# Layer norm of the group after next in other units of VectorE's program, ScalarE's bank copies ahead of the unit's exponentials: first attention of a two-layer cross-attention kernel

## The chip, the cores and the metric

The kernel runs on one core of one Trainium2 chip. The metric is the time of one execution on the device in microseconds (us); less is better. Engines are named as in the profile: PE (TensorE, matmuls and transposes), PEld (its weight loads), DVE (VectorE), ACT (ScalarE), POOL (GpSimd), SP (SyncE, which here only issues DMAs; SPq is its queue).

## The reference

Two layers, each a cross-attention and a feed-forward, over x (64 batches x 128 rows x 128) and ctx (64 x 77 x 128). The change touches only the first cross-attention:

```python
x = x + xattn0(layernorm(x), ctx, ctx, Wq, bq, Wk, bk, Wv, bv, Wo, bo)
# xattn0: 16 heads of 8 columns
q, k, v = heads(queries @ Wq + bq), heads(keys @ Wk + bk), heads(values @ Wv + bv)
w = softmax(q @ k.T / sqrt(128))
out = merge_heads(w @ v) @ Wo + bo
# layernorm(x) = (x - mean) / sqrt(var + 1e-5) over the last axis
```

## The kernel before

The whole program is four stages (first attention, first feed-forward, second attention, experts). The first attention, function attention0, fills the span up to about 425 us. It goes over 16 groups of GB = 4 batches. A group has UNITS = 8 units: a unit is one batch and one half of its 16 heads. All engines run hand-written orders, one step per group; steps are paired in a hardware loop, with the first and the last ones written out. Engines meet at semaphores only, and each engine's instructions run strictly in their order. In step g, unit u of the main chain is:

- PE: scores of unit u + 2 into a_psS (`scores`, L682), transposes of the probabilities of u into a_psT (`transpose_probs`, L692), weighted values of unit u - 1 into a_psO (`weigh`, L707).
- DVE: `shift` of unit u + 2 (row maxima L438, subtraction L442), and every second unit `divide` (reciprocal L452, product a_o L454).
- ACT: `keep_pT` (a_probsT, L586) and `exponentials` of unit u + 2 (a_probs, L578).

Into the same step g is laid the preparation of group g + 1 and the end of group g - 1, all through the single PSUM bank a_psM:

- keys: PE `keys` (L643), ACT `keep_kh` (L565), DVE `rest_of_keys` (a_kl, L422; the value split in two parts kh and kl). SP stores both parts to DRAM (k_parts) and loads them back spread over partitions (a_kfour). When that has landed, POOL builds the block-diagonal key tile of each batch (`spread_keys`, a_kbd, L335), four instructions per group. `scores` of batch b waits for instruction b.
- queries: PE `transpose_x` of the normalised rows (L632), ACT `keep_xT`, PE `queries` (L637), ACT `keep_qh` (L558), DVE `rest_of_queries` (a_ql, L430), SP through q_parts to a_qfour.
- values: PE `project_values` (L651), ACT `keep_vals` (L571), PE `values` in units 5 to 7 (L664, L668), DVE `keep_values` (a_vx, L411): parts 0 and 1 in units 6 and 7, part 2 in unit 0 of the next step.
- end of group g - 1: PE `transpose_o` (L714), ACT `keep_oT` (a_oT, L592), PE `project` (L720), DVE `residual` (L462).
- layer norm, for a group: DVE `stats_of` (L389 and L395), POOL `norm` (variance plus epsilon L320, power L322), DVE `normalise` (a_xn, L402, one instruction per batch), POOL `add_bo` (L326).

Before the change, the layer norm of group g + 2 goes so. `stats_of` is in unit 5 of step g, `normalise` for batches 0 and 1 at the end of unit 7, and for 2 and 3 in unit 0 of step g + 1, just behind `rest_of_keys`. POOL runs `add_bo`, a_kbd of batches 0 and 1, `norm`, a_kbd of batches 2 and 3. `weigh` of unit 6 waits for the `divide` of unit 6; `keys` waits for `keep_values` part 2.

Of the kernel before, what the change touches and what calls it, by code (L numbers as in the profile page):

```python
# [25 lines left out]
GB = 4  # L26
G = B // GB
# [4 lines left out]
UNITS = 2 * GB  # L32
# [20 lines left out]
def hold(engine, sem, value, passed):  # L53

    engine.wait_ge(sem, value)  # L55
    engine.sem_inc(passed)  # L56
# [70 lines left out]
def attention0(nc, sem, x, ctxT, X, xg, pack, par, P, halves, epsilons, passed, W1r):  # L127
# [10 lines left out]
    with ExitStack() as stack:  # L138
# [101 lines left out]
        with nc.Block() as block:  # L240
            @block.sync
            def _(sp):
                def load(g, p, before):
                    if before is not None:
                        hold(sp, x_in[p], 16 * before, passed)
                        hold(sp, ctx_in[p], 16 * before, passed)
                        hold(sp, vals_done, g - 1, passed)
                    sp.dma_start(xg(g), x[bass.ds(g * GB, GB)].rearrange("b p d -> p b d")).then_inc(x_in[p], 16)
                    sp.dma_start(ctx[:, p], ctxT[:, bass.ds(g * GB, GB), :]).then_inc(ctx_in[p], 16)

                def spread_k(g, p):

                    sp.wait_ge(kh_done, g + 1)
                    sp.dma_start(k_parts[p, 0], kh[:].bitcast(F32)).then_inc(k_out, 16)
                    sp.wait_ge(kl_done, g + 1)
                    sp.dma_start(k_parts[p, 1], kl[:].bitcast(F32)).then_inc(k_out, 16)
                    hold(sp, k_out, 32 * g + 32, passed)
                    if later(g, 1):
                        hold(sp, k_four, 64 * g, passed)
                        hold(sp, kbd_done, GB * g, passed)  # L260
                    for r in range(4):
                        sp.dma_start(k4[32 * r:32 * r + 32],
                                     k_parts[p, r % 2].rearrange("(j i) c -> i j c", j=QUADS)).then_inc(k_four, 16)

                def spread_q(g, p):

                    sp.wait_ge(qh_done, g + 1)
                    sp.dma_start(q_parts[p, 0], qh[:].bitcast(F32)).then_inc(q_out, 16)
                    sp.wait_ge(ql_done, g + 1)
                    sp.dma_start(q_parts[p, 1], ql[:].bitcast(F32)).then_inc(q_out, 16)  # L270
                    hold(sp, q_out, 32 * g + 32, passed)
                    if later(g, 1):
                        hold(sp, q_four[0], 64 * g, passed)
                        hold(sp, q_four[1], 64 * g, passed)
                    if later(g, 2):
                        hold(sp, s_done, UNITS * (g - 1), passed)
                    for part in range(2):
                        at, end = part * GB * S // 2, (part + 1) * GB * S // 2
                        for r in range(4):
                            sp.dma_start(q4[p][32 * r:32 * r + 32, :, at:end].bitcast(F32),  # L280
                                         q_parts[p, r // 2][:, at:end].rearrange("(j i) c -> i j c", j=QUADS)
                                         ).then_inc(q_four[part], 16)

                load(0, 0, None)
                sp.dma_start(par[:, 0:FIRST_COLS], pack[:, 0:FIRST_COLS]).then_inc(params_in, 16)
                load(1, 1, None)
                sp.dma_start(par[:, FIRST_COLS:], pack[:, FIRST_COLS:]).then_inc(later_params_in, 16)

                def step(g, p, before):
                    spread_k(g, p)  # L290
                    spread_q(g, p)
                    if before is not None:
                        load(g + 2, p, before)
                step(0, 0, 1)
                step(1, 1, 1)
                with sp.Fori(1, G // 2 - 1) as h:
                    step(2 * h, 0, h + 1)
                    step(2 * h + 1, 1, h + 1)
                step(G - 2, 0, None)
                step(G - 1, 1, None)  # L300
                for p in range(2):
                    sp.wait_ge(x_in[p], 16 * (G // 2))
                    sp.wait_ge(ctx_in[p], 16 * (G // 2))
                sp.wait_ge(later_params_in, 16)
                sp.wait_ge(k_four, 64 * G)
                for part in range(2):
                    sp.wait_ge(q_four[part], 64 * G)

            @block.gpsimd
            def _(pool):  # L310
# [39 lines left out]
                def step(g, p, after_next=True):  # L350

                    add_bo(g + 1)
                    spread_keys(g + 1, 1 - p, (0, 1))
                    if after_next:
                        norm(g + 2)
                    spread_keys(g + 1, 1 - p, (2, 3))

                step(0, 0)
                with pool.Fori(0, G // 2 - 2) as h:
# [17 lines left out]
            def _(dve):  # L377
# [121 lines left out]
                def step(g, p, again, prev=True, nxt=True, after_next=True):  # L499

                    for u in range(UNITS):
                        if prev and u == 0:
                            keep_values(g, p, 2)
                        if nxt and u >= UNITS - 2:
                            keep_values(g + 1, 1 - p, u - UNITS + 2)
                        if u < UNITS - 2:
                            shift(g, u + 2)
                        elif nxt:
                            shift(g + 1, u + 2 - UNITS)
                        if prev and u == 4:  # L510
                            residual(g - 1)
                        if nxt and u == 0:
                            rest_of_keys(g + 1)
                            if prev:
                                normalise(g + 1, (2, 3))
                        if u % 2 == 0 and (prev or u):
                            divide(g if u else g - 1, p if u else 1 - p, (u // 2 - 1) % GB)
                        if nxt and not prev and u == 1:
                            normalise(1, range(GB))
                        if nxt and u == (2 if prev else 3):  # L520
                            rest_of_queries(g + 1)
                        if nxt and after_next and u == 5:
                            stats_of(g + 2, p, again)
                        if nxt and after_next and u == UNITS - 1:
                            normalise(g + 2, (0, 1))
                        if not prev and u == 5:
                            set_ones(1)
                        if not nxt and u == 2:
                            sum_weights()
                        if not nxt and u == 5:  # L530
                            halve_means()
                        if not nxt and u in (5, 6):
                            mark_weights(u - 5)
# [12 lines left out]
            def _(act):  # L546
# [56 lines left out]
                def step(g, p, prev=True, nxt=True):  # L603

                    for u in range(UNITS):
                        if nxt and u == 5:
                            keep_vals(g + 1)
                        if prev and u == 4:
                            keep_oT(g - 1)
                        keep_pT(g, u)  # L610
                        if nxt:
                            if u == 0:
                                keep_kh(g + 1)
                            if u == (1 if prev else 2):
                                keep_xT(g + 1)
                            if u == (2 if prev else 3):
                                keep_qh(g + 1)
                        if u < UNITS - 2:
                            exponentials(g, u + 2)
                        elif nxt:  # L620
                            exponentials(g + 1, u + 2 - UNITS)
# [4 lines left out]
            def _(pe):  # L626
# [111 lines left out]
                def step(g, p, again_next, prev=True, nxt=True):  # L738

                    for u in range(UNITS):  # L740
# [4 lines left out]
                        if not prev and u == UNITS - 1:  # L745
                            pe.wait_ge(ones_set, 2 * CH)
                        transpose_probs(g, u)
                        if nxt and u == 0:
                            keys(g + 1, 1 - p, again_next)
                        if nxt and u == (1 if prev else 2):  # L750
                            pe.wait_ge(kl_done, g + 2)
                            transpose_x(g + 1)
                        if nxt and u == (2 if prev else 3):
                            queries(g + 1)
                        if prev and u == 4:
# [6 lines left out]
                        if u:  # L762
                            weigh(g, p, u - 1)
                        elif prev:
                            weigh(g - 1, 1 - p, UNITS - 1)
                        if prev and u == 3:
                            if nxt:
                                pe.wait_ge(ql_done, g + 2)
# [1144 lines left out]
```

## Time and profile before

| what | value |
|---|---|
| median of 3 runs | 1097.94 us (1092.19 to 1100.43) |
| the profiled execution's own time | 1097.63 us |
| its span, first to last instruction | 1095.9 us |
| busy share PE / DVE / POOL / ACT | 84% / 63% / 57% / 48% |
| mean granted TensorE clock (1 is full) | 0.903 over the span, 1.00 from 100 to 400 us |
| one step of the first attention, from 100 to 380 us | 24.77 us |

The last line is the distance between two successive `keys` of PE. The shares are means over four stages with different limits, so the rows below are taken from the first attention alone. There the steps repeat to within some hundredths of a microsecond, and one of them, from 207 to 232 us, stands for thirteen. A row's start and duration are read as a place on a common clock: where an instruction begins a few hundredths after another engine's row ends, that is what released it.

### The profile page before, as it was taken

Reading aid. Unit: us, or ns where it says so; the run is one execution under the profiler, and the core shown is the slowest. Engines: PE = TensorE matmul, PEld = TensorE weight load, DVE = VectorE, ACT = ScalarE, POOL = GpSimd, SP = SyncE. Lnnn points to the kernel's source line nnn. Section 1 sums busy time; section 2 is a strip of 40 time slices with the busy share of each in tenths; the row PEclk is TensorE's granted clock in tenths of the full one; section 3 lists DMA queues with packets and bytes.
Section 4 is the critical chain, followed back from the end, with each engine's and each line's share of the span. In section 5 each row is a group of like instructions: output and inputs, shape, how many; then the busy total and the mean of one; then the engine's idle time right before and its main releaser. Section 6 shows DMA issues by size and latency. Waiting matters only on the chain. (4 is left out here: it accounts for less than half of the span.)

```text
span 1095.9 us, 23787 instructions
## 1 busy us (share of the span) xinstructions
PE 925.1 (84%) x6274; PEld 815.3 (74%) x6274; DVE 694.7 (63%) x2352; ACT 530.2 (48%) x1052; POOL 627.0 (57%) x495
## 2 busy tenths in 40 slices
PE   3999999899998996999789888872399999899981
PEld 2888888888888895899556566552399999798981
DVE  3778888878888886776377667665145445344440
ACT  1545555555555553555244545441255555455540
POOL 4644444544454434433125777777387878787776
PEclk9799999999999997999767878775699999999996
DMA  6443444445443323000102322222254555454443
GB/s 196 112 109 108 119 119 128 118 129 129 116 107 107 104 82 141 33 0 1 59 16 65 90 74 74 80 70 75 62 71 65 70 70 68 58 66 60 64 56 29
DMA packets 105128, 90.49 MB, mean 83 GB/s; under 512 B 11425, under 2 KB 97442, under 8 KB 104930
## 3 DMA queue, kind: packets, MB, share of 16 engines
q1 hardware_dynamic: 80002, 71.43, 24.0%
q0 software_dynamic: 24960, 18.11, 12.4%
q10 hardware_dynamic: 128, 0.53, 0.2%
q8 instruction: 14, 0.23, 0.1%
q14 instruction: 24, 0.20, 0.1%
HBM read 54.44 MB, written 37.85 MB: 84 GB/s over the span
## 5 line engine op out<-in xcount | busy, mean ns | idle before, releaser
L1704 POOL DMA_INDIRECT out<-d_y,d_numbers x144 | 233.3, 1620 | 74.6 <-issue 39.6
L335 POOL TENSOR_TENSOR a_kbd<-a_kfour,par 128x1232 fp32r<-128x1232 f32 x64 | 143.8, 2268 | 92.6 <-DMA a_kfour<-k_parts 92.6
L707 PEld LDWEIGHTS a_psO<-a_vx,a_probsT 128*128 128x128 f32 x1280 | 157.8, 194 | 18.0 <-issue 13.4
L1770 ACT ACTIVATE d_hT<-d_psU,d_w 128x256 f32<-128x256 f32 x288 | 130.6, 474 | 81.2 <-PE d_psU L1810 77.0
L707 PE MATMUL a_psO<-a_vx,a_probsT 128*128 128x72 f32 x1280 | 163.2, 275 | 3.1 <-DVE a_o L454 3.1
L1810 PE MATMUL d_psU<-d_xT,d_w 128*128 128x256 f32 x576 | 152.7, 389 | 10.5 <-DVE d_w L1726 8.5
L1819 PEld LDWEIGHTS d_psY<-d_w,d_hT 128*128 128x128 f32 x1152 | 152.5, 193 | 7.6
L1228 POOL DMA_INDIRECT rows<-c_drow,c_slot x128 | 124.3, 971 | 50.8 <-issue 34.7
L1819 PE MATMUL d_psY<-d_w,d_hT 128*128 128x128 f32 x1152 | 153.0, 276 | 0.0
L578 ACT ACTIVATE a_probs<-a_shifted 128x616 f32<-128x616 f32 x128 | 91.8, 717 | 88.3 <-DVE a_shifted L442 85.8
L1810 PEld LDWEIGHTS d_psU<-d_xT,d_w 128*128 128x128 f32 x576 | 100.1, 193 | 21.8 <-issue 11.4
L438 DVE TENSOR_REDUCE a_most<-a_psS 128x8 f32<-128x616 f32 x128 | 101.4, 792 | 20.9 <-PE a_psS L682 20.8
L586 ACT COPY a_probsT<-a_psT 128x640 f32<-128x640 f32 x128 | 88.2, 689 | 50.2 <-PE a_psT L692 48.8
L442 DVE TENSOR_TENSOR a_shifted<-a_psS,a_most 128x616 f32<-128x616 f32 x128 | 102.3, 799 | 6.6
L692 PE MATMUL a_psT<-par,a_probs 128*128 128x128 f32 x640 | 93.7, 278 | 0.0
L1726 DVE COPY d_w<-W 128x1156 f32 x72 | 59.5, 827 | 44.7 <-issue 44.4
L1734 DVE TENSOR_TENSOR d_yb<-d_psY,d_w 128x256 f32<-128x256 f32 x72 | 30.5, 423 | 85.2 <-PE d_psY L1819 85.0
L682 PE MATMUL a_psS<-a_kbd,a_qfour 128*128 128x308 f32 x256 | 71.6, 363 | 11.1 <-DMA a_qfour<-q_parts 7.5
L692 PEld LDWEIGHTS a_psT<-par,a_probs 128*128 128x128 f32 x640 | 79.8, 143 | 0.5 <-ACT a_probs L578 0.2
L970 PEld LDWEIGHTS b_psY<-par,b_hT 128*128 128x128 f32 x512 | 66.5, 191 | 5.4
L970 PE MATMUL b_psY<-par,b_hT 128*128 128x128 f32 x512 | 66.9, 274 | 0.0
L928 ACT ACTIVATE b_hT<-b_psU,par 128x512 f32<-128x512 f32 x64 | 44.0, 688 | 40.2 <-PE b_psU L962 39.9
(200 smaller groups left out, 1533.9 us busy)
## 6 DMA issues: line engine op xcount, KB each, us to landing
a_qfour<-q_parts SPq DMA_DIRECT2D x128, 128.0 KB, 3.0
a_kfour<-k_parts SPq DMA_DIRECT2D x64, 154.0 KB, 3.2
d_xt<-rows SPq DMA_DIRECT2D x72, 130.0 KB, 2.2
W<-weights SPq DMA_DIRECT2D x8, 578.0 KB, 7.9
X<-x_in SPq DMA_DIRECT2D x16, 256.0 KB, 3.3
q_parts<-a_qh SPq DMA_DIRECT2D x16, 256.0 KB, 3.0
q_parts<-a_ql SPq DMA_DIRECT2D x16, 256.0 KB, 2.0
out<-X SPq DMA_DIRECT2D x16, 256.0 KB
```

The lines of the kernel that those rows point to most:

```text
L335: nc.gpsimd.tensor_tensor(kbd[p][:, b].rearrange("p j (h k) -> p j h k", k=KEYS), k4[:, :, b * KEYS:(b + 1) * KEYS].unsqueeze(2).to_broadc ...
L438: nc.vector.tensor_reduce(most[u % 2][:], scores, AX_X, ALU.max).then_inc(max_done, 1)
L442: nc.vector.tensor_tensor(shifted[u % 2][:].rearrange("p (a h k) -> p a h k", a=2, k=KEYS), scores, most[u % 2][:].rearrange("p (a h) -> p ...
L578: nc.scalar.activation(probs[u % 2][:, 0:HH * KEYS], shifted[u % 2][:], ACT.Exp, scale=SCALE).then_inc(exp_done, 1)
L692: last = nc.tensor.transpose(psT[:, c * 128:(c + 1) * 128], probs[u % 2][:, c * 128:(c + 1) * 128], P("ident"))
L707: last = mm(psO[:, half * 128:half * 128 + VALUES], probsT[u % 2][:, c * 128:(c + 1) * 128], vx[p][:, c, 2 * b + half, 0:VALUES], start=c ...
L970: last = mm(psY[p][:, b * D:(b + 1) * D], hT[p][:, c, b * S:(b + 1) * S], P("W2T")[:, c * D:(c + 1) * D], start=c == 0, stop=c == FC - 1)
L1228: nc.gpsimd.indirect_dma_start(rows, bass.IndirectOffsetOnAxis(ap=slot[p][:, j, b:b + 1], axis=0), drow[p][j][:, b, :], None).then_inc(sen ...
L1704: nc.gpsimd.indirect_dma_start(out, bass.IndirectOffsetOnAxis(ap=numbers[k][:, j:j + 1].bitcast(U32), axis=0), y[k][:, j, :], None, comput ...
L1770: nc.scalar.activation(hT[k % 2][:, c, :], psU[c][:, 0:TT], ACT.Gelu, bias=w[k][:, 2 * FF + c:2 * FF + c + 1]).then_inc(gelu_done, 1)
L1810: mm(psU[c][:, 0:TT], w[(k + ahead) % 4][:, c * 128:(c + 1) * 128], xT[(k + ahead) % 2][:], start=True, stop=True).then_inc(up_done, 1)
L1819: done = mm(psY[k % 2][:, j * D:(j + 1) * D], hT[k % 2][:, c, j * 128:(j + 1) * 128], w[k][:, FF + c * D:FF + (c + 1) * D], start=c == 0, ...
```

## The change

It reorders instructions on all five engines in the first attention; nothing is computed differently, and the number of compute instructions stays.

- DVE: `rest_of_keys` moves from the end of unit 0 to the head of unit 1, `rest_of_queries` from the end of unit 2 to the head of unit 3. `stats_of` moves from unit 5 to the end of unit 2, `normalise` of all four batches to the end of unit 5.
- POOL: `norm` now stands ahead of all four a_kbd instructions.
- ACT: `keep_oT` moves from ahead of `keep_pT` in unit 4 to behind it in unit 3, ahead of that unit's exponentials; `keep_vals` from ahead of `keep_pT` in unit 5 to behind it in unit 4.
- PE: `keys` and `transpose_x` now stand behind `weigh` of their unit instead of ahead of it.
- SP: the load of x runs one group further ahead than before (group g + 3 behind group g's queries); the load of ctx stays.

```diff
 SP
-                load(0, 0, None)
+                load_x(0, 0, None)
+                load_ctx(0, 0, None)
...
+                load_x(2, 0, 1)
+                def step(g, p, before, x_before):
                     spread_k(g, p)
                     spread_q(g, p)
                     if before is not None:
-                        load(g + 2, p, before)
+                        load_ctx(g + 2, p, before)
+                    if x_before is not None:
+                        load_x(g + 3, 1 - p, x_before)
 POOL
                     add_bo(g + 1)
-                    spread_keys(g + 1, 1 - p, (0, 1))
                     if after_next:
                         norm(g + 2)
-                    spread_keys(g + 1, 1 - p, (2, 3))
+                    spread_keys(g + 1, 1 - p, range(GB))
 DVE
                         if prev and u == 0:
                             keep_values(g, p, 2)
+                        if nxt and u == 1:
+                            rest_of_keys(g + 1)
+                        if nxt and u == (3 if prev else 4):
+                            rest_of_queries(g + 1)
...
-                        if nxt and u == 0:
-                            rest_of_keys(g + 1)
-                            if prev:
-                                normalise(g + 1, (2, 3))
...
-                        if nxt and u == (2 if prev else 3):
-                            rest_of_queries(g + 1)
+                        if nxt and after_next and u == 2:
+                            stats_of(g + 2, p, again)
                         if nxt and after_next and u == 5:
-                            stats_of(g + 2, p, again)
-                        if nxt and after_next and u == UNITS - 1:
-                            normalise(g + 2, (0, 1))
+                            normalise(g + 2, range(GB))
 ACT
-                        if nxt and u == 5:
-                            keep_vals(g + 1)
-                        if prev and u == 4:
-                            keep_oT(g - 1)
                         keep_pT(g, u)
...
+                            if u == 4:
+                                keep_vals(g + 1)
+                        if prev and u == 3:
+                            keep_oT(g - 1)
 PE
                         transpose_probs(g, u)
-                        if nxt and u == 0:
-                            keys(g + 1, 1 - p, again_next)
-                        if nxt and u == (1 if prev else 2):
-                            pe.wait_ge(kl_done, g + 2)
-                            transpose_x(g + 1)
...
                             weigh(g - 1, 1 - p, UNITS - 1)
+                        if nxt and u == 0:
+                            keys(g + 1, 1 - p, again_next)
+                        if nxt and u == (1 if prev else 2):
+                            pe.wait_ge(kl_done, g + 2)
+                            transpose_x(g + 1)
```

The rows of the program follow, from the step that is written out behind the loop (it holds what a step in the loop holds). Line numbers of the changed kernel are 8 to 10 higher. First DVE, the units 5 to 7 before: the pair L438, L442 is a `shift`, a_vx is `keep_values`, a_rden and a_o are the `divide`.

```order
L438 TENSOR_REDUCE a_most<-a_psS 128x8
L442 TENSOR_TENSOR a_shifted<-a_psS,a_most 128x616
L389 BN_STATS a_stats<-X 128x6 x4
L395 BN_AGGR a_mv<-a_stats 128x2 x4
L411 TENSOR_TENSOR a_vx<-a_psM,par 128x8x3x8 x2
L438 TENSOR_REDUCE a_most<-a_psS 128x8
L442 TENSOR_TENSOR a_shifted<-a_psS,a_most 128x616
L452 RECIPROCAL a_rden<-a_psO 128x16
L454 TENSOR_TENSOR a_o<-a_psO,a_rden 128x128
```

The same place on DVE in the changed kernel, from the `shift` of unit 5 to the `divide` of unit 6:

```order
L448 TENSOR_REDUCE a_most<-a_psS 128x8
L452 TENSOR_TENSOR a_shifted<-a_psS,a_most 128x616
L412 TENSOR_SCALAR a_xn<-X,a_mv,a_rstd 128x128 x4
L421 TENSOR_TENSOR a_vx<-a_psM,par 128x8x3x8 x2
L448 TENSOR_REDUCE a_most<-a_psS 128x8
L452 TENSOR_TENSOR a_shifted<-a_psS,a_most 128x616
L462 RECIPROCAL a_rden<-a_psO 128x16
L464 TENSOR_TENSOR a_o<-a_psO,a_rden 128x128
```

The four a_xn instructions now stand where the statistics stood, ahead of `keep_values` part 0, a `shift` and the `divide` of unit 6.

Second, DVE in units 2 and 3, before: `shift`, `divide`, a_ql, `shift`.

```order
L438 TENSOR_REDUCE a_most<-a_psS 128x8
L442 TENSOR_TENSOR a_shifted<-a_psS,a_most 128x616
L452 RECIPROCAL a_rden<-a_psO 128x16
L454 TENSOR_TENSOR a_o<-a_psO,a_rden 128x128
L430 SCALAR_TENSOR_TENSOR a_ql<-a_psM,par,a_qh 128x512
L438 TENSOR_REDUCE a_most<-a_psS 128x8
L442 TENSOR_TENSOR a_shifted<-a_psS,a_most 128x616
```

And in the changed kernel, DVE, the same units:

```order
L448 TENSOR_REDUCE a_most<-a_psS 128x8
L452 TENSOR_TENSOR a_shifted<-a_psS,a_most 128x616
L462 RECIPROCAL a_rden<-a_psO 128x16
L464 TENSOR_TENSOR a_o<-a_psO,a_rden 128x128
L399 BN_STATS a_stats<-X 128x6 x4
L405 BN_AGGR a_mv<-a_stats 128x2 x4
L440 SCALAR_TENSOR_TENSOR a_ql<-a_psM,par,a_qh 128x512
L448 TENSOR_REDUCE a_most<-a_psS 128x8
L452 TENSOR_TENSOR a_shifted<-a_psS,a_most 128x616
```

The statistics of the group after next came between the `divide` of unit 2 and a_ql.

## Rows read from the trace of the kernel before

**Rows 1.** Busy time by engine, 100 to 150 us: PE, PEld, DVE, ACT, POOL, clock, DMA.

```profile
100.00:150.00 50.00, 45.39 (x357) 42.09 (x356) 41.73 (x92) 27.85 (x43) 22.90 (x14) 1.00 0.47 123
```

**Rows 2.** Groups by line, 100 to 380 us: busy us, mean ns | idle before, releaser.

```profile
L442 DVE TENSOR_TENSOR a_shifted<-a_psS,a_most 128x616 f32<-128x616 f32 x90 | 71.9, 799 | 5.0
L438 DVE TENSOR_REDUCE a_most<-a_psS 128x8 f32<-128x616 f32 x90 | 71.2, 791 | 9.7 <-PE a_psS L682 9.6
...
L720 PE MATMUL a_psM<-par,a_oT 128*128 128x128 f32 x88 | 12.4, 284 | 10.7 <-ACT a_oT L592 10.7
...
L643 PE MATMUL a_psM<-a_ctx,par 128*128 128x308 f32 x22 | 8.6, 475 | 11.9 <-DVE a_vx L411 11.9
...
L643 PEld LDWEIGHTS a_psM<-a_ctx,par 128*128 128x128 f32 x22 | 3.3, 188 | 14.5 <-DVE a_vx L411 14.5
```

**Rows 3.** Waits, 100 to 380 us: total us, times, longest us.

```profile
POOL a_kbd L335 <- DMA a_kfour<-k_parts: 60.7, 11, 5.8
```

**Rows 4.** Timeline of one step, 207 to 232 us: start, duration, instruction, [idle <-releaser].

```profile
206.99 0.79 PE L643 MATMUL a_psM<-a_ctx,par 128*128 128x308 f32 x2 [1.07 <-DVE a_vx L411]
...
207.61 1.23 PE L707 MATMUL a_psO<-a_vx,a_probsT 128*128 128x72 f32 x10
...
208.54 0.54 DVE L422 SCALAR_TENSOR_TENSOR a_kl<-a_psM,par,a_kh 128x308 fp32r<-128x308 f32 x1
...
208.65 0.53 PE L682 MATMUL a_psS<-a_kbd,a_qfour 128*128 128x308 f32 x2
...
214.38 0.26 DVE L452 RECIPROCAL a_rden<-a_psO 128x16 f32<-128x16 f32 x1 [0.84 <-PE a_psO L707]
...
214.88 0.74 DVE L430 SCALAR_TENSOR_TENSOR a_ql<-a_psM,par,a_qh 128x512 fp32r<-128x512 f32 x1
...
216.19 0.60 PE L714 MATMUL a_psM<-par,a_o 128*128 128x128 f32 x4
...
216.63 4.49 POOL L335 TENSOR_TENSOR a_kbd<-a_kfour,par 128x1232 fp32r<-128x1232 f32 x2 [5.57 <-DMA a_kfour<-k_parts]
...
217.82 0.67 ACT L592 ACTIVATE a_oT<-a_psM,par 128x512 f32<-128x512 f32 x1
...
218.63 1.13 PE L720 MATMUL a_psM<-par,a_oT 128*128 128x128 f32 x8 [1.00 <-ACT a_oT L592]
...
223.63 0.86 DVE L389 BATCH_NORM_STATS2 a_stats<-X 128x6 f32 x4
...
225.17 0.61 DVE L411 TENSOR_TENSOR a_vx<-a_psM,par 128x192 f32<-128x192 f32 x2
...
226.60 4.50 POOL L335 TENSOR_TENSOR a_kbd<-a_kfour,par 128x1232 fp32r<-128x1232 f32 x2
...
228.04 1.30 PE L707 MATMUL a_psO<-a_vx,a_probsT 128*128 128x72 f32 x10 [0.25 <-DVE a_o L454]
...
231.76 0.79 PE L643 MATMUL a_psM<-a_ctx,par 128*128 128x308 f32 x2 [1.08 <-DVE a_vx L411]
```

**Rows 5.** Timeline of DVE: a_xn beside a_kbd at 230 us, and alone.

```profile
33.20 1.11 DVE L402 TENSOR_SCALAR a_xn<-X,a_mv,a_rstd 128x128 f32<-128x128 f32 x4
...
229.88 1.30 DVE L402 TENSOR_SCALAR a_xn<-X,a_mv,a_rstd 128x128 f32 x1
```

**Rows 6.** Timeline, 418 to 421.5 us: DVE's weight marks against POOL's 128x512 operations.

```profile
418.13 0.48 DVE L497 TENSOR_SCALAR a_below<-par,a_minus_half 128x512 f32<-128x512 f32 x1
...
419.74 0.51 DVE L496 TENSOR_SCALAR a_above<-par,a_half_mean 128x512 f32<-128x512 f32 x1
...
420.04 1.15 POOL L370 TENSOR_TENSOR a_above<-a_above,par 128x512 f32<-128x512 f32 x1
420.17 1.31 DVE L497 TENSOR_SCALAR a_below<-par,a_minus_half 128x512 f32<-128x512 f32 x1
```

**Rows 7.** Timelines of POOL and of DVE at 571 us, in the second attention.

```profile
571.37 2.91 POOL L1238 TENSOR_TENSOR c_rstd<-c_veps,halves 128x16 f32<-128x16 f32 x1
...
571.92 1.11 DVE L1341 TENSOR_SCALAR c_xn<-X,c_mv,c_rstd 128x128 f32<-128x128 f32 x4
```

More of the change, by code:

```diff
@@ L242, in _, with load_x, load_ctx @@
             def _(sp):
-                def load(g, p, before):
+                def load_x(g, p, before):
                     if before is not None:
                         hold(sp, x_in[p], 16 * before, passed)
+                    sp.dma_start(xg(g), x[bass.ds(g * GB, GB)].rearrange("b p d -> p b d")).then_inc(x_in[p], 16)
+                def load_ctx(g, p, before):
+                    if before is not None:
                         hold(sp, ctx_in[p], 16 * before, passed)
                         hold(sp, vals_done, g - 1, passed)
-                    sp.dma_start(xg(g), x[bass.ds(g * GB, GB)].rearrange("b p d -> p b d")).then_inc(x_in[p], 16)
                     sp.dma_start(ctx[:, p], ctxT[:, bass.ds(g * GB, GB), :]).then_inc(ctx_in[p], 16)
@@ L282, in spread_q @@
                                          ).then_inc(q_four[part], 16)
-                load(0, 0, None)
+                load_x(0, 0, None)
+                load_ctx(0, 0, None)
                 sp.dma_start(par[:, 0:FIRST_COLS], pack[:, 0:FIRST_COLS]).then_inc(params_in, 16)
-                load(1, 1, None)
+                load_x(1, 1, None)
+                load_ctx(1, 1, None)
                 sp.dma_start(par[:, FIRST_COLS:], pack[:, FIRST_COLS:]).then_inc(later_params_in, 16)
-                def step(g, p, before):
+                load_x(2, 0, 1)
+                def step(g, p, before, x_before):
                     spread_k(g, p)
@@ L292, in step @@
                     if before is not None:
-                        load(g + 2, p, before)
[L294 to L300, printed above, removed]
+                        load_ctx(g + 2, p, before)
+                    if x_before is not None:
+                        load_x(g + 3, 1 - p, x_before)
+                step(0, 0, 1, 1)
+                step(1, 1, 1, 2)
+                with sp.Fori(1, G // 2 - 2) as h:
+                    step(2 * h, 0, h + 1, h + 1)
+                    step(2 * h + 1, 1, h + 1, h + 2)
+                step(G - 4, 0, G // 2 - 1, G // 2 - 1)
+                step(G - 3, 1, G // 2 - 1, None)
+                step(G - 2, 0, None, None)
+                step(G - 1, 1, None, None)
                 for p in range(2):
```

## The prediction

> **What bounds the kernel now.** I read the busy times of a stretch of the first attention first. PE is busy 45.4 of 50 us at the full granted clock, DVE 41.7, POOL and ACT about half [rows 1]. So PE sets the pace there, with some 2.3 us of idle time in each step of 24.77 us (keys at 206.99 and again at 231.76 [rows 4]). The groups by line tell where it lies: eleven steps hold 11.9 us of waiting ahead of `keys` for a_vx and 10.7 us ahead of `project` for a_oT, so 1.1 and 1.0 us a step [rows 2].
>
> The timeline shows why `keys` waits, and that it closes a loop [rows 4]. Statistics start at 223.63; through POOL's `norm` the second pair of a_kbd starts at 226.60 (2.97 us later) and ends at 231.10. DVE's a_xn, issued at 229.88, takes 1.30 us and ends at 231.18, 0.08 us after that pair. Four of them alone take 1.11 us, about 0.26 each [rows 5]. So a_xn stood still until POOL's a_kbd was through. Then come the second a_xn, a_vx and `keys`. The step is 8.1 us (statistics to `keys`) plus 16.6 us (`keys` to statistics).
>
> A rule of the Trainium skill bears on this (SBUF — State Buffer, section "SBUF: two separate sides"): a port pair is shared by DVE and GpSimd, and the one that starts first holds it for its whole instruction while the other is blocked; this speaks against putting four a_xn among four a_kbd. The rows agree for a_kbd [rows 5]. But POOL's 2.91 us power operation does not hold back four c_xn issued 0.55 us after its start: 1.11 us, as if alone [rows 7]. By the rule the step comes out as forecast below, by rows 7 as in the third rival.
>
> **The change, part by part.** Both PE waits are attacked. `keys` goes behind `weigh`, and nothing slow stands ahead of the a_vx it needs: 1.1 us off. a_oT is now ahead of an exponential: at 216.19 the transposes start, take 0.60 us, and a_oT starts only at 217.82 although it could at 216.83 [rows 4]: 1.0 us off. Without anything new, a step would be 24.77 - 2.1, about 22.6 us. Costs that are nothing on the path: statistics, a_kl and a_vx are as many as before; ACT is busy half of the time; the x load is a group earlier and no one waits for it (only the start of the kernel may lose up to 1 us, since one more 256 KB load goes ahead of the first keys; I take 0.5).
>
> New waits. (a) a_ql stands behind the statistics. Those take 1.54 us of DVE (223.63 to 225.17 [rows 4]). `transpose_o` waits for a_ql, and behind it on PE stand the whole of units 4 and 5. By PE alone it would go one `weigh` (1.04 us, 207.61 to 208.65) and some 0.2 behind the `divide`; it now goes 1.54 + 0.74 + 0.06 = 2.3 us behind it. That leaves a PE wait of about 1.1 us: half of the gain is given back. (b) `normalise` in unit 5 falls among four a_kbd, without a gap between them now. Where exactly?
>
> Take the start of the statistics as zero. POOL's train of four starts at +2.97, as now (the keys' data must be there too, see the second rival). Each a_kbd is 2.25 us (4.49 for two), so they end at +5.2, +7.5, +9.7 and +12.0. `transpose_o` starts at +2.3. Now it is 7.44 us from there to the end of the `shift` of unit 5 (216.19 to 223.63 [rows 4]); 1.0 comes off with a_oT, 0.2 goes on, since `residual` stands behind a `shift` that is late itself. So the first a_xn is issued at +9.0, some 0.7 us before the third a_kbd ends. It waits for that.
>
> What then? In [rows 6] DVE has two such operations in a row, L496 and L497, and POOL one, L370, ready at 420.04 between them. L497 is issued at 420.17 when L496 is through. It needs 0.48 us alone, but ends at 421.48, 0.29 after L370. So POOL got in between the two. With one or two a_xn between the third and the fourth a_kbd, the rest waits for the fourth: DVE is free again at +12.0 + 0.2 (the slip of the fourth) + 0.3 = +12.5. I take this.
>
> Then on DVE: a_vx part 0 (0.52), a `shift` (maxima 0.79 and subtraction 0.80 overlap by 0.04 us [rows 2]: 1.55), and the `divide` of unit 6, whose end releases `weigh` 0.7 us after its start. `weigh` of unit 6 starts at +12.5 + 0.5 + 1.55 + 0.7 = +15.2. From it to the next `keys` it is 3.72 us now (228.04 to 231.76). The wait for a_vx comes off (1.08 by PE, 1.32 by its weight load [rows 2, 4]), and a `weigh` of 1.04 now stands ahead of `keys`: 3.5. From `keys` to the reciprocal of unit 2 it is 7.39 now (206.99 to 214.38), less that `weigh`: 6.3. The `divide` is 0.5 (214.38 to 214.88). Then the next statistics. Step: 15.2 + 3.5 + 6.3 + 0.5 = 25.5 us. PE's wait of about 1 us ahead of `transpose_o` lies inside this loop's slack, as PE stands some 2.3 us ahead of `weigh` of unit 6.
>
> So 0.7 us are added in each of 13 full steps: +9.1. In the last two, which have no layer norm ahead, a_oT gives twice 1.0: -2.0. The start: +0.5. The profiled execution took 1097.63 us, near the median of 1097.94. Forecast: 1097.6 + 9.1 - 2.0 + 0.5 = 1105.2, say 1105 us. The terms are uncertain by 0.3 us a step, so 4 to 5 us in all: 1099 to 1112 is this case's own range. A measurement of this kernel can tell about 1% (11 us) from no change; this is within it.
>
> **Rivals.**
>
> First: POOL does not get in, and all four a_xn run behind the third a_kbd. DVE is free at +9.7 + 0.08 + 0.8 = +10.6 instead of +12.5, and the step is 25.5 - 1.9 = 23.6 us. That is -1.2 in 13 steps, -15 and -1.5 more: 1081 us. For it: L370 came between L496 and L497 once only, and it stood ready 0.13 us before L497, whereas the fourth a_kbd and the next a_xn become ready within some hundredths of each other. Against it: POOL needs to win once in three chances.
>
> Second, the slower side: the keys' data come late. Now the train starts 7.55 us after a_kl ends (208.54 + 0.54 = 209.08, to 216.63 [rows 4]); by the waits the wait was 5.5 us on average and 5.8 at most [rows 3], so up to 7.8. In the new order a_kl ends about 2 us behind the start of `keys`, as now (206.99 to 209.08), and the statistics start 6.3 + 0.5 = 6.8 us behind it, so 4.8 us behind a_kl; with 2.97 more `norm` lets the train start 7.7 us behind a_kl. If data come later than that, every tenth costs a tenth in all 13 steps. Above 8.0 the kernel is slower by over 1%: 0.95 a step and more. At 8.3 it is 1105 + 13 x 0.6 = 1113 us. For it: the store of the queries' first part now follows a_kl by 3.9 us instead of 4.9, so right behind the keys' loads, and the times are at the edge already. Against it: these loads are then issued already.
>
> Third: a_kbd holds back a_xn little when it is not the last of a train, or `normalise` comes so that it holds nothing (by rows 7). Then the step is PE's own: 22.6 plus the 0.5 to 1.1 that (a) costs, 23.1 to 23.7 less what hides it; I take 23.1. -1.7 in 13 steps: 1074 us. Against it speak both of the held rows [rows 5, 6].
>
> Whether the waits are removed at all is no open question: ahead of `keys` and of `project` the rows of the program say it. A step in which a_xn is issued behind the end of the third a_kbd, not ahead, gives the forecast's time too, since the fourth holds it then.
>
> **How the numbers follow.** The forecast's case has 0.57: 0.44 of it within 1% and 0.13 above, by its own spread. The first rival 0.22 and the third 0.06 give faster. The second has 0.15: 0.10 slower, 0.05 within. Together: faster 0.28, within 1% 0.49, slower 0.23. The range must take in the first rival below, with its spread, and the second above: 1077 to 1115 us.
>
> **What would show it.** After the change: no wait ahead of `keys`, less than 0.3 us ahead of `project`, about 1 us ahead of `transpose_o` for a_ql. POOL's a_kbd as four in one piece of 9.0 to 9.3 us. In the a_xn group a maximum near 2 us or more: one that waits less than 1 us, one that waits for a whole a_kbd. `weigh` of unit 6 waits about 2 us for a_o. The step is 25.5 us. The forecast is wrong if the four a_xn take under 2 us together (first rival; then the step is 23.6), or if they take 1.1 us (third), or if a_kbd starts on the data and not on `norm` and over 8 us behind a_kl (second). It is also wrong if the scores of the next group wait long for a_qfour, whose data start from an a_ql that now comes later in the step.

## The result and the profile after

The changed kernel takes 1138.4 us (median of 4 runs, 1137.28 to 1145.12) against 1095.79 us before: a ratio of 1.040, 95% interval 1.035 to 1.045. It is slower by 4%; forecast were 1105 us and a range up to 1115. The profiled execution has a span of 1136.2 us, 40.3 more than before.

Where the time came from is seen first in the timeline at the start of the next stage, whose first statistics stand in these rows of before and of after:

```profile
427.47 0.87 DVE L870 BATCH_NORM_STATS2 b_stats<-X 128x6 f32<-128x128 f32 x4 [0.32 <-PEq L240]
```

```profile
463.21 0.87 DVE L878 BATCH_NORM_STATS2 b_stats<-X 128x6 f32<-128x128 f32 x4 [0.32 <-PEq L240]
```

35.7 us are in the first attention. The other 4.6 are in stages whose code is the same; over the 13 kernels of this study that remainder of the span ran from 661 to 673 us (673 in the changed kernel, 668 in the kernel before), so a difference of this size comes without any change. Where two kernels are compared closely below, it is by the start of this row, the end of the first attention.

The groups by line of after, 100 to 400 us, answer to [rows 2]; the columns are the same:

```profile
L412 DVE TENSOR_SCALAR a_xn<-X,a_mv,a_rstd 128x128 f32 x44 | 40.8, 985 | 0.0
...
L672 PE MATMUL a_psM<-a_vals,par 77*128 77x192 f32 x88 | 20.6, 359 | 17.1 <-DVE a_vx L421 17.1
...
L728 PE MATMUL a_psM<-par,a_oT 128*128 128x128 f32 x85 | 12.1, 284 | 0.4
...
L651 PE MATMUL a_psM<-a_ctx,par 128*128 128x308 f32 x22 | 8.6, 476 | 0.0
...
L722 PE MATMUL a_psM<-par,a_o 128*128 128x128 f32 x44 | 7.2, 286 | 11.1 <-DVE a_ql L440 11.1
```

Both waits that the change went for are gone: `keys` (L651) 0.0 and `project` (L728) 0.4 us in eleven steps. Two stand in their place: 1.0 us a step ahead of `transpose_o` (L722), and 1.6 us ahead of `values` (L672) for a_vx, which DVE gives late because an a_xn takes 985 ns on average instead of about 0.3 us.

The timeline of one step of after, 201 to 230 us, answers to [rows 4]:

```profile
201.40 0.87 DVE L399 BATCH_NORM_STATS2 a_stats<-X 128x6 f32 x4
...
203.72 0.66 PE L722 MATMUL a_psM<-par,a_o 128*128 128x128 f32 x4 [0.92 <-DVE a_ql L440]
...
204.46 8.95 POOL L346 TENSOR_TENSOR a_kbd<-a_kfour,par 128x1232 fp32r<-128x1232 f32 x4
...
210.36 3.64 DVE L412 TENSOR_SCALAR a_xn<-X,a_mv,a_rstd 128x128 f32 x4
...
211.76 1.23 PE L715 MATMUL a_psO<-a_vx,a_probsT 128*128 128x72 f32 x10
...
213.92 0.61 DVE L421 TENSOR_TENSOR a_vx<-a_psM,par 128x192 f32<-128x192 f32 x2
...
214.59 0.92 PE L672 MATMUL a_psM<-a_vals,par 77*128 77x192 f32 x4 [1.60 <-DVE a_vx L421]
...
216.79 2.38 PE L715 MATMUL a_psO<-a_vx,a_probsT 128*128 128x72 f32 x10 [0.42 <-DVE a_o L464]
...
223.28 0.73 PE L651 MATMUL a_psM<-a_ctx,par 128*128 128x308 f32 x2
...
229.25 0.26 DVE L462 RECIPROCAL a_rden<-a_psO 128x16 f32<-128x16 f32 x1 [0.77 <-PE a_psO L715]
...
229.88 0.87 DVE L399 BATCH_NORM_STATS2 a_stats<-X 128x6 f32 x4
```

The four a_xn are issued inside POOL's train and take 3.64 us instead of 1.11 [rows 5]. The reader is to see one thing more: `weigh`, ten passes, takes 1.23 us at 211.76 and 2.38 us at 216.79. The busy time of PE by windows shows why; the third number behind a window's length is the granted clock:

```profile
209.00:213.00 4.00, 3.99 (x34) 1.00 0.83 239
213.00:215.00 2.00, 0.41 (x2) 1.00 0.14 42
215.00:217.00 2.00, 1.57 (x12) 0.79 0.00 0
217.00:219.00 2.00, 2.00 (x11) 0.50 0.00 0
219.00:221.00 2.00, 2.00 (x10) 0.50 0.00 0
221.00:223.00 2.00, 2.00 (x12) 0.50 0.00 0
223.00:227.00 4.00, 4.00 (x34) 1.00 0.23 79
```

PE did next to nothing from 213 to 215 us; from about 216 to 223 the clock is at 0.5, 1.2 instead of 2.4 GHz, while PE is busy all the time. Over 100 to 400 us the clock is 0.91, where it was 1.00. The step shown is 28.5 us. Two `keys` with twelve steps between them, in the timeline of PE:

```profile
86.87 0.73 PE L651 MATMUL a_psM<-a_ctx,par 128*128 128x308 f32 x2
...
417.36 1.33 PE L651 MATMUL a_psM<-a_ctx,par 128*128 128x308 f32 x2
```

So 27.5 us a step, between 25.5 and 29.7, against 24.77.

Not every one of these steps lost the clock. Behind ten of the twelve holds from 102 to 405 us it fell; PE had waited 1.45 to 2.22 us for a_vx there. Behind the other two it had waited 1.06 and 1.10 us, and the clock stayed at 1.00. This is PE behind one of the two:

```profile
382.96 0.92 PE L672 MATMUL a_psM<-a_vals,par 77*128 77x192 f32 x4 [1.10 <-DVE a_vx L421]
...
385.17 1.31 PE L715 MATMUL a_psO<-a_vx,a_probsT 128*128 128x72 f32 x10 [0.46 <-DVE a_o L464]
```

`weigh` takes 1.31 us here, not 2.38.

### The profile page after: what moved, and what is told of

It is laid out like the page before. It is cut to its first block and busy times, and to the rows that moved or that the text cites. A ratio compares the mean times of both kernels' runs of the same rounds, so it can differ in the third digit from the quotient of the medians.

```text
span 1136.2 us, 23742 instructions
## 1 busy us (share of the span) xinstructions
PE 956.6 (84%) x6274; PEld 846.3 (74%) x6274; DVE 719.5 (63%) x2352; ACT 526.1 (46%) x1052; POOL 628.7 (55%) x495
## 5 line engine op out<-in xcount | busy, mean ns | idle before, releaser
L715 PEld LDWEIGHTS a_psO<-a_vx,a_probsT 128*128 128x128 f32 x1280 | 171.9, 211 | 14.6 <-issue 13.4
L715 PE MATMUL a_psO<-a_vx,a_probsT 128*128 128x72 f32 x1280 | 176.8, 291 | 3.6 <-DVE a_o L464 3.6
L346 POOL TENSOR_TENSOR a_kbd<-a_kfour,par 128x1232 fp32r<-128x1232 f32 x64 | 143.2, 2269 | 30.4 <-DMA a_kfour<-k_parts 29.8
L331 POOL TENSOR_TENSOR a_veps<-a_mv,epsilons 128x4 f32<-128x4 f32 x16 | 3.2, 200 | 203.5 <-DVE a_mv L405 203.5
L700 PE MATMUL a_psT<-par,a_probs 128*128 128x128 f32 x640 | 100.1, 291 | 0.0
L690 PE MATMUL a_psS<-a_kbd,a_qfour 128*128 128x308 f32 x256 | 77.7, 388 | 11.6 <-DMA a_qfour<-q_parts 7.7
L700 PEld LDWEIGHTS a_psT<-par,a_probs 128*128 128x128 f32 x640 | 85.1, 151 | 0.8 <-ACT a_probs L586 0.2
```

The lines of the kernel that those rows point to most:

```text
L346: nc.gpsimd.tensor_tensor(kbd[p][:, b].rearrange("p j (h k) -> p j h k", k=KEYS), k4[:, :, b * KEYS:(b + 1) * KEYS].unsqueeze(2).to_broadc ...
L700: last = nc.tensor.transpose(psT[:, c * 128:(c + 1) * 128], probs[u % 2][:, c * 128:(c + 1) * 128], P("ident"))
L715: last = mm(psO[:, half * 128:half * 128 + VALUES], probsT[u % 2][:, c * 128:(c + 1) * 128], vx[p][:, c, 2 * b + half, 0:VALUES], start=c ...
```

## The experiments

My theory after the result: the hold of a_xn by a_kbd makes a step of 25.5 us, as forecast, and PE's idle time behind it takes the clock down, which makes the other 2 us. Rivals: the new order of PE or the wait for a_ql costs the time; or the clock is only a companion.

**e1, the layer norm behind the train.** Changed kernel with

```diff
-                        if nxt and after_next and u == 5:
+                        if nxt and after_next and u == UNITS - 1:
                             normalise(g + 2, range(GB))
```

> The changed kernel with normalise of all four batches moved from the end of unit 5 to the end of unit 7, about 5 us later and behind POOL's four a_kbd; the rest of the change stays. Theory (the four a_xn are held by POOL's a_kbd, PE runs dry behind them, and the granted clock then falls to half for some 6 us): no a_xn above 0.4 us, clock 1.00 from 100 to 400 us, a step of about 23.0 us with a wait of about 1 us ahead of transpose_o for a_ql, in all 1073 us (1068 to 1080), faster than before by 2%. Rival (the reordering itself, by its new waits for a_ql or by PE's order, costs the time): the step stays above 26 us and the whole above 1125 us.

Measured: 1074.3 us, ratio to before 0.978 (0.973 to 0.983). The step is 23.35 us, an a_xn 342 ns on average, the clock 1.00 from 100 to 400 us, the wait for a_ql 0.9 us a step, nearly as in the changed kernel. With one call moved, a loss of 4% is a gain of 2%. The rival that blames the order of the rest falls.

**e2, a_xn at its place, but reading PSUM.**

```diff
+                def normalise_other(g):
+                    dve.wait_ge(rstd_done, g + 1)
+                    dve.wait_ge(xT_done, g)
+                    for b in range(GB):
+                        nc.vector.tensor_scalar(xn[:, b, :], psS[1][:, 0, 0:D], mv[:, b, 0:1], rstd[:, b:b + 1],
+                                                ALU.subtract, ALU.mult).then_inc(xn_done, 1)
...
-                            normalise(g + 2, range(GB))
+                            normalise_other(g + 2)
```

> The changed kernel, but the four a_xn instructions of unit 5 read the scores that lie in PSUM instead of X, at the same place, in the same number and with the same waits; the layer norm of x is left out of groups 2 to 15, so the output is not the reference's. Theory (a_xn is held because it shares its way into SBUF with POOL's a_kbd, which an operand in PSUM does not need): each a_xn takes 0.3 us, clock 1.00, a step of about 23 us, 1074 us in all. Rival (what holds a_xn is its place in the order, or the release of its rstd): a_xn still takes 0.9 and 2.3 us and the whole stays at 1138 us.

Measured: 1080.2 us, ratio 0.987 (0.984 to 0.990), step 23.27 us, clock 1.00. Its group by line, 100 to 380 us:

```profile
L419 DVE TENSOR_SCALAR a_xn<-a_psS,a_mv,a_rstd 128x128 f32<-128x128 f32 x45 | 15.4, 403 | 0.0
```

403 ns instead of 985, in the same unit beside the same a_kbd. So it is not the place in the order or a late rstd; it hangs on where this instruction reads from. The layer norm is left out in this kernel, so it shows the cause and is no remedy as it stands.

**e3, PE kept busy while it waits.** Changed kernel; `fill(10, ...)` ahead of `values` in unit 6 and `fill(3, ...)` ahead of `weigh` in unit 7:

```diff
+                def fill(n, bank, shifts):
+                    pe.wait_ge(shift_done, shifts)
+                    for _ in range(n):
+                        nc.tensor.transpose(bank[:, 0, 384:512], P("ident"), P("ident"))
...
+                        if nxt and u == UNITS - 1:
+                            fill(3, psS[0], UNITS * (g + 1) + 1)
...
+                        if nxt and u == 6:
+                            fill(10, psS[1], UNITS * (g + 1))
```

> The changed kernel with 10 idle transposes of the identity on PE in unit 6 ahead of values part 1, and 3 in unit 7 ahead of weigh, both where PE waits for DVE; they go to unused columns of a scores bank. a_xn is held as before this edit. Theory (of the 42 us lost, my walk of 25.5 us a step explains 9, and the fall of the granted clock behind PE's idle time the rest): the clock stays at 1.00, the step is 25.5 us with a_xn held as long as now, 1108 us in all (1103 to 1114). Rival (the clock is only a companion, and the step is long because DVE is late): the step stays at 27 us and more, above 1125 us.

Measured: 1104.8 us, ratio to before 1.008 (1.005 to 1.012). More work on the busiest engine made the kernel 34 us faster. Groups by line and the window from 100 to 370 us (PE, PEld, DVE, ACT, POOL, clock):

```profile
L412 DVE TENSOR_SCALAR a_xn<-X,a_mv,a_rstd 128x128 f32 x44 | 40.4, 977 | 0.0
```

```profile
100.00:370.00 270.00, 253.80 (x1997) 235.05 (x1996) 234.73 (x464) 140.57 (x222) 118.16 (x73) 1.00 0.42 111
```

The a_xn are held as long as before this edit (977 and 985 ns), the clock is 1.00, and every step is 25.5 to 25.8 us. In the timeline, the stretch from `weigh` of unit 6 to `keys`:

```profile
204.39 1.26 PE L728 MATMUL a_psS<-par 128*128 128x128 f32 x10
...
206.26 0.92 PE L672 MATMUL a_psM<-a_vals,par 77*128 77x192 f32 x4 [0.60 <-DVE a_vx L421]
...
208.47 1.31 PE L715 MATMUL a_psO<-a_vx,a_probsT 128*128 128x72 f32 x10
...
212.01 0.73 PE L651 MATMUL a_psM<-a_ctx,par 128*128 128x308 f32 x2
```

3.54 us, where the changed kernel's step above has 223.28 - 216.79 = 6.49. This parts the loss. The medians do it with the noise of the other stages in them: 34 us between the changed kernel and e3. The end of the first attention does it more closely. These are its rows in e3 and in e1:

```profile
435.33 0.87 DVE L887 BATCH_NORM_STATS2 b_stats<-X 128x6 f32<-128x128 f32 x4 [0.32 <-PEq L240]
```

```profile
409.42 0.87 DVE L878 BATCH_NORM_STATS2 b_stats<-X 128x6 f32<-128x128 f32 x4 [0.33 <-PEq L240]
```

The clock is 463.2 - 435.3 = 27.9 us, the late DVE behind the hold 435.3 - 409.4 = 25.9 us, and without both the reorder gains 427.5 - 409.4 = 18.1 us. Together that is the loss of 35.7. The 7.9 us by which e3 is longer than before are what the hold costs less what the rest of the change gains.

**e11, half of the filler.** As e3 with `fill(5, ...)` in unit 6 and none in unit 7.

> As e3_pe_filler with 5 idle transposes in unit 6 instead of 10 and none in unit 7: PE waits about 1 us for a_vx and 0.4 us for a_o in each step instead of 1.6 and 0.4. Theory (the clock falls behind PE's idle time in the step, and the rest of the loss is DVE's 25.5 us a step): with about 0.7 us less of it the clock falls in a few steps or none; steps of 25.5 us, some of 28, 1104 to 1118 us. Rival (any idle place there takes the clock down): clock 0.91 and 1130 us or more.

Measured: 1113.7 us, ratio 1.016 (1.011 to 1.022). PE waits 1.0 us a step for a_vx. From a_ql to a_ql, nine of its steps are 25.5 to 25.7 us, three are 29.0, 30.4 and 30.9. The wait of 1.0 us is a mean. In the three steps that lost the clock it was 1.38, 0.96 and 1.50:

```profile
154.96 0.92 PE L672 MATMUL a_psM<-a_vals,par 77*128 77x192 f32 x4 [1.38 <-DVE a_vx L421]
...
209.00 0.92 PE L672 MATMUL a_psM<-a_vals,par 77*128 77x192 f32 x4 [0.96 <-DVE a_vx L421]
...
291.03 0.92 PE L672 MATMUL a_psM<-a_vals,par 77*128 77x192 f32 x4 [1.50 <-DVE a_vx L421]
```

In the others it was at most 1.17. So the two longest waits lost it, and so did one that was no longer than others that kept it. The fall of the clock is shown by this and by e3 to follow PE's idle time, but not by a sharp bound. Windows of 50 us:

```profile
100.00:150.00 50.00, 45.28 (x357) 41.95 (x357) 43.12 (x88) 25.78 (x42) 21.40 (x15) 1.00 0.45 115
150.00:200.00 50.00, 44.69 (x325) 41.51 (x325) 41.27 (x83) 24.34 (x39) 18.77 (x13) 0.93 0.41 105
200.00:250.00 50.00, 46.07 (x327) 43.01 (x326) 39.94 (x75) 23.86 (x38) 20.48 (x12) 0.90 0.37 94
```

**e5 and e6, one or two a_xn inside the train.** Changed kernel with k = 1 and k = 2:

```diff
                         if nxt and after_next and u == 5:
-                            normalise(g + 2, range(GB))
+                            normalise(g + 2, range(k))
+                        if nxt and after_next and u == UNITS - 1:
+                            normalise(g + 2, range(k, GB))
```

> The changed kernel with one of the four normalise instructions left in unit 5 and three at the end of unit 7, behind POOL's a_kbd. Theory (DVE gets one a_xn into the gap between two a_kbd and every further one waits for the next gap): the one a_xn of unit 5 takes about 0.9 us, which is the wait for the third a_kbd alone; DVE is free 2.7 us earlier than in the changed kernel, PE hardly waits for a_vx in unit 6, the clock stays at 1.00; a step of 23.4 us, 1076 us (1070 to 1083). Rival (the presence of any a_xn in the train makes PE run dry and drops the clock): a clock under 0.95 and above 1100 us.

> As e5_one_in_u5, but two a_xn in unit 5 and two in unit 7. Theory: the second one loses to POOL's fourth a_kbd and takes 2.3 us as in the changed kernel, so DVE is free only 0.5 us earlier than there, PE waits about 1 us or more for a_vx, and the step is 25.0 us with the clock at 1.00, up to 28 where it falls: 1098 to 1130 us. Rival (the place between two a_kbd has room for two): both are through in 1.2 us, 1076 us as e5.

Measured: 1072.7 us, ratio 0.981 (0.977 to 0.986), and 1105.3 us, ratio 1.012 (1.007 to 1.016). The steps are 23.1 us with one, and 25.0 us with two while the clock holds (ten steps lie within 24.5 and 25.5; two, of 28.6 and 28.1, lost the clock, behind waits for a_vx of 1.47 and 0.92 us). The timelines of DVE, with one and with two:

```profile
192.79 0.81 DVE L412 TENSOR_SCALAR a_xn<-X,a_mv,a_rstd 128x128 f32 x1
...
198.27 0.85 DVE L412 TENSOR_SCALAR a_xn<-X,a_mv,a_rstd 128x128 f32 x3
```

```profile
201.52 3.05 DVE L412 TENSOR_SCALAR a_xn<-X,a_mv,a_rstd 128x128 f32 x2
...
209.20 0.59 DVE L412 TENSOR_SCALAR a_xn<-X,a_mv,a_rstd 128x128 f32 x2
```

One costs 0.81 us, two cost 3.05: the second waits for a whole a_kbd. Only one gets in between the third a_kbd and the fourth.

**e7 and e8, parts of the change undone on top of e1.** e7 puts ScalarE back in the order of before, e8 PE:

```diff
 e7, ACT
+                        if nxt and u == 5:
+                            keep_vals(g + 1)
+                        if prev and u == 4:
+                            keep_oT(g - 1)
                         keep_pT(g, u)
...
-                            if u == 4:
-                                keep_vals(g + 1)
-                        if prev and u == 3:
-                            keep_oT(g - 1)
 e8, PE (removed behind weigh)
                         transpose_probs(g, u)
+                        if nxt and u == 0:
+                            keys(g + 1, 1 - p, again_next)
+                        if nxt and u == (1 if prev else 2):
+                            pe.wait_ge(kl_done, g + 2)
+                            transpose_x(g + 1)
```

> As e1_norm_late, but ScalarE in the order of before: keep_oT in unit 4 and keep_vals in unit 5, both ahead of keep_pT and so behind the exponentials of the unit before. Theory (a_oT ahead of an exponential is worth about 1 us of each step to PE, more where its transposes come late): PE waits 1 to 1.5 us ahead of project, the step goes from 23.35 to 24.4 to 24.9 us, 1088 to 1096 us. Rival (the wait ahead of transpose_o for a_ql hides it): within 3 us of e1.

> As e1_norm_late, but on PE keys and transpose_x stand ahead of weigh again, as before the change. Theory (keys needs the a_vx of keep_values part 2, which in e1 stands behind four a_xn of 1.0 us on DVE; with weigh ahead of it that wait is covered): keys waits 0.5 to 0.8 us, the step is 23.9 us instead of 23.35, 1081 us (1076 to 1086). Rival (an earlier keys makes a_kl and the rest of the preparation earlier and pays for its wait): within 3 us of e1, 1074 us.

Measured: e7 1103.9 us, ratio 1.010 (1.006 to 1.013), e8 1084.9 us, ratio 0.988 (0.981 to 0.995). In e8 the time is in its range; the step is 24.14 us, 0.2 more than expected, with 0.4 us of waiting ahead of `keys` (expected were 0.5 to 0.8) and 0.3 ahead of `transpose_x` for a_kl. e7 came out above its range. Its group by line, 100 to 380 us, has the expected wait of 1.4 us a step, and most steps are 24.6 to 24.7 us:

```profile
L728 PE MATMUL a_psM<-par,a_oT 128*128 128x128 f32 x88 | 14.3, 312 | 15.7 <-ACT a_oT L600 15.7
```

But three of thirteen are 27.5 to 27.7, with the clock at 0.89 to 0.99 in their windows of 50 us. This was not foreseen: behind a wait of 0.9 for a_ql and one of 1.4 for a_oT, with some 1.5 us of work between them, the clock fell too.

**e9, ScalarE's part alone on the kernel before.** The same ACT edit as in the change, nothing else.

> The kernel before with ScalarE's part of the change alone: keep_oT in unit 3 and keep_vals in unit 4, each behind keep_pT and ahead of the exponentials. Theory (the loop of before is 16.6 us from keys to statistics and 8.1 from statistics to keys, and a_oT lies in the first): the wait of PE ahead of project falls from 1.0 to under 0.3 us, the step from 24.77 to 23.8 us, keys still waits 1.1 us for a_vx; 1083 us (1078 to 1088). Rival (the loop closes over POOL and the gain only lengthens another wait): 1093 us and more.

Measured: 1078.4 us, ratio 0.983 (0.976 to 0.990). The groups by line, 100 to 380 us:

```profile
L720 PE MATMUL a_psM<-par,a_oT 128*128 128x128 f32 x88 | 12.4, 284 | 0.4
...
L643 PE MATMUL a_psM<-a_ctx,par 128*128 128x308 f32 x24 | 9.4, 475 | 13.1 <-DVE a_vx L411 13.1
```

The step is 23.83 us; `keys` keeps its wait (13.1 us in twelve steps). The first attention ends at 413.8 us, 13.7 earlier than before, where the whole reorder without the hold (e1) gains 18.1. So this part alone has three quarters of what the change as it was written could gain.

**e4 and e10, where the next wait is.** e4 is e1 with a_ql back behind the `divide`; e10 is the changed kernel with the layer norm elsewhere:

```diff
 e4, DVE
-                        if nxt and u == (3 if prev else 4):
+                        if nxt and u == (2 if prev else 3):
                             rest_of_queries(g + 1)
 e10, DVE (besides the edit of e4)
-                        if nxt and after_next and u == 2:
+                        if nxt and prev and u == 0:
+                            normalise(g + 1, range(GB))
...
+                        if nxt and after_next and u == 5:
                             stats_of(g + 2, p, again)
-                        if nxt and after_next and u == 5:
-                            normalise(g + 2, range(GB))
 e10, POOL
+                    spread_keys(g + 1, 1 - p, range(GB))
                     if after_next:
                         norm(g + 2)
-                    spread_keys(g + 1, 1 - p, range(GB))
```

> As e1_norm_late, and rest_of_queries moved back ahead of the statistics, to behind the divide of unit 2. Theory (in e1 the step is bound by PE with one wait of about 1 us ahead of transpose_o, which a_ql behind 1.54 us of statistics makes): that wait goes, the step is about 22.2 us, 1063 us in all (1058 to 1070). Rival (once the hold is gone, DVE or the data of the next group bind the step): no gain over e1, and a wait of the scores for a_kbd or a_qfour, or of weigh for a_o, in its place.

> The changed kernel with the layer norm in other places: statistics back in unit 5, a_ql directly behind the divide of unit 2, POOL's norm behind all four a_kbd, and all four normalise of group g + 1 at the end of unit 0 of step g, where POOL waits for data. Theory (what bounds e1 and e5 at 23.1 to 23.4 us is PE with one wait of 1.1 us for a_ql, and e4 only moved that wait to residual because DVE was late by the statistics): no a_xn is held, no wait ahead of transpose_o, under 0.3 us ahead of project and project_values; a step of 22.0 to 22.4 us, 1060 us (1055 to 1066), the fastest of all. Rival (four a_xn in unit 0 make a_kl late, and transpose_x or the next scores wait instead): 1072 us and more.

e4: 1077.1 us, ratio 0.983 (0.980 to 0.986), a miss. Its step is 23.2 us, 0.15 less than e1's. The wait ahead of `transpose_o` went, and one of 0.9 us ahead of `project_values` for `residual` came: DVE was late by the statistics, and whoever asked next paid. e10: 1068.3 us, ratio 0.974 (0.969 to 0.980), the fastest measured of all, with steps of 22.2 to 22.7 us. That is a little above its range of 1055 to 1066. Its groups by line, 100 to 340 us:

```profile
L690 PE MATMUL a_psS<-a_kbd,a_qfour 128*128 128x308 f32 x172 | 48.0, 360 | 2.8 <-DMA a_qfour<-q_parts 2.8
L728 PE MATMUL a_psM<-par,a_oT 128*128 128x128 f32 x88 | 12.4, 284 | 0.4
L412 DVE TENSOR_SCALAR a_xn<-X,a_mv,a_rstd 128x128 f32 (+1 forms) x44 | 12.2, 341 | 0.1
...
L722 PE MATMUL a_psM<-par,a_o 128*128 128x128 f32 x44 | 6.6, 272 | 0.0
```

No a_xn is held and no PE wait for another engine is left but 0.3 us a step for the queries' data. By the medians the order against e5 is not settled, as the intervals overlap. In the profiled executions the first attention of e10 ends at 395.7 us and that of e5 at 405.1.

The trace of e10 holds something more. Its statistics stand beside a_kbd again:

```profile
204.08 8.95 POOL L346 TENSOR_TENSOR a_kbd<-a_kfour,par 128x1232 fp32r<-128x1232 f32 x4 [6.06 <-DMA a_kfour<-k_parts]
...
208.96 0.86 DVE L399 BATCH_NORM_STATS2 a_stats<-X 128x6 f32 x4
```

They read and write SBUF as a_xn does, start in the middle of POOL's train, and take 0.86 us, no more than outside it. So a_kbd does not hold every VectorE instruction on SBUF; it holds a_xn.

## Why the prediction was wrong

It said: within 1%, 1105 us. It is slower by 4%, outside the range. Its steps one by one:

- **The two PE waits go.** Right (0.0 and 0.4 us in eleven steps). e9 and e8 give what each part is worth: steps of 23.83 instead of 24.77 us with ScalarE's part, and of 24.14 instead of 23.35 us with PE's part taken out.
- **A wait of about 1.1 us for a_ql comes.** Right: 11.1 us in eleven steps.
- **Where a_xn falls.** The first was forecast 9.0 us behind the start of the statistics, some 0.7 ahead of the end of the third a_kbd. Measured: 210.36 - 201.40 = 8.96.
- **POOL gets in between, and DVE is free at +12.5.** Measured: 213.92 - 201.40 = 12.52. I had left open one or two a_xn in the gap; it is one (e5, e6). In the step shown the four take 0.90, 2.31, 0.33 and 0.33 us. The Trainium skill's rule of the shared port pair (SBUF — State Buffer, section "SBUF: two separate sides") holds for a_xn beside a_kbd here, though not beside the power operation of [rows 7]. The same page's section "Who interferes with whom" names `tensor_scalar` among the operations that can take the pair; a_xn is one, and the 403 ns of e2, where it reads PSUM, agree.
- **`weigh` of unit 6 at +15.2.** Measured 216.79 - 201.40 = 15.39.
- **From it to the next `keys` 3.5 us.** This is the step that failed. It took the 3.72 us of [rows 4], a stretch at full clock, and put it behind a wait of PE that was not there before. Measured: 6.49 us in the step shown, of it some 6 us at half the clock; with the clock kept up (e3) 3.54 us. I said that PE's wait lies in the slack of DVE's loop. That was so for the 1 us ahead of `transpose_o`; but the idle time behind the hold has a price beyond its own length. I had forecast "about 2 us" of it, all ahead of `weigh` of unit 6 for a_o; in the step shown 1.60 us came ahead of `values` for a_vx and 0.42 ahead of `weigh`.
- **The rest of the loop, 6.3 + 0.5.** Measured 5.97 + 0.63.
- **The step of 25.5 us.** The sum is right where its condition, full clock, holds: the changed kernel has steps of 25.56 and 25.48 us, and e3 has 25.5 to 25.8 in all of them, 1104.8 us in all against the forecast of 1105. That it meets the forecast to the microsecond is in part luck: the twelve steps between two `keys` add 9.9 us to the kernel before, where 0.7 a step would be 8.4, and behind them 3.0 us come off instead of 2.0. The missing term is the clock, 27.9 us of the first attention: 23.5 in these twelve steps (27.5 - 25.6 in each), 4.4 ahead of and behind them.

The rivals: the first (all four through behind the third a_kbd), the second (late keys' data: a_kbd waited for data in 2 of 11 steps, 1.0 us in all) and the third (no hold) did not occur. That a stall could change the rate of the engine behind it was in none of them, though the page of before showed clocks below 1 in its other stages. The Trainium skill describes this (TensorE: Matmul & The Clock Gate, section "HAM oscillation — how this bites in real kernels"): a wait that comes back in each turn of a loop can take the clock down in each turn, so that every turn starts slow. Its example waits for a DMA, longer than PE waits here. The trace agrees in kind: the clock fell behind ten of twelve holds, after waits of 1.45 to 2.22 us.

## What to carry to other kernels

A forecast that adds a wait on TensorE longer than those of the trace it starts from needs a second term beside its length: the work behind it at half the clock, some 3 us here for a wait of 1.6. A train of a_kbd without gaps held each `tensor_scalar` from SBUF to SBUF but the one that got in between two of them, and did not hold the statistics; so look in the trace which instructions are held, and put those where GpSimd waits, as e10 does. And undo a reorder part by part: here ScalarE's four lines had three quarters of its gain, and one call in another unit turned the loss into a gain.

## What the runs showed of the hardware that was not expected

- The clock fell behind every wait for a_vx of 1.45 us or more: ten in the changed kernel from 102 us on, one in e6 (1.47), one in e11 (1.50). Of the shorter ones most kept it, with 1.06 and 1.10 us in the changed kernel and up to 1.40 in e6, but it fell behind 1.38 and 0.96 in e11 and behind 0.92 in e6. With 0.9 to 1.1 for a_ql and 1.4 to 1.5 for a_oT (e7) it fell in three steps of thirteen, though the waits repeat from step to step within 0.1 us. In the kernel before, waits of 1.1 and 1.0 us lost it in no step from 100 to 380 us. What decides at the shorter waits stays open; no run separates the length of one wait from the sum of several.
- Once fallen, it stayed at 0.5 for some 6 us while PE was busy throughout, in the step shown from about 216 to 223 us.
- Ten idle transposes (1.26 us) and three more in a step gave back 27.9 us of the first attention, and 34 us of the median.
- Between the third a_kbd and the fourth exactly one a_xn was let in: 0.81 us for one, 3.05 for two. The statistics, on SBUF too, were not held by a_kbd at all (0.86 us, e10).
